# A graph layer on one core: the tail in half units with slots filled during the last product, and the first graph's adjacency turned by TensorE

## The chip, the cores and the metric

One core of a Trainium2 chip. The metric is the device time of one execution in microseconds (us), the median of several.

## What is computed

```python
def _L0_gnn_ref(x, adj, router_w, router_b, expert_w, bn_gamma, bn_beta):
    # x, adj: (16, 1024, 1024) f32; four experts' weights of 1024 x 1024
    scores = x.mean(axis=1) @ router_w + router_b
    top1 = jnp.argmax(scores, axis=-1)
    W = expert_w[top1]
    support = jnp.einsum('bnh,bhk->bnk', x, W)
    out = jnp.einsum('bnm,bmk->bnk', adj, support)
    ...  # batch-norm sums s, ss and counts over all graphs of one expert
    mean = s / cnt
    var = ss / cnt - mean * mean
    m = mean[top1][:, None, :]
    inv = jax.lax.rsqrt(var[top1][:, None, :] + BN_EPS)
    y = (out - m) * inv * bn_gamma[top1][:, None, :] + bn_beta[top1][:, None, :]
    return jax.nn.relu(y)
x = _layernorm(x + _L0_gnn_ref(x, adj, ...), axis=-1)
```

## The kernel before

Each of 16 graphs takes two products of 1024 x 1024 ("runs", adj first), each in seven Strassen-Winograd steps of 512 x 512, and each step in two pairs of blocks; every operand is split into a high and a low part, and three products of the parts are summed in PSUM. ScalarE makes the high parts, VectorE the sums and the low parts, and VectorE also turns adj (32 x 32 blocks, from loads cut to fit), which TensorE needs transposed. GpSimd's DMA queue sums x over its rows for the router: eight transfers of 512 KB per graph, for the first graph in four rounds of two. The result of every graph goes to a scratch in HBM, for batch norm needs the sums of all 16. In the tail ("units" of 512 rows, 32 in all; the last graph's two are still in SBUF and come first) the scratch and x are loaded into six slots, ScalarE applies batch norm and relu, TensorE turns the tiles, VectorE adds x and takes the statistics of the layer norm, ScalarE scales, and the unit is stored. A slot's scratch part is loaded again when its tiles are turned, its x part when the unit is stored.

Of the kernel before, what the change touches and what calls it, by code (L numbers as in the profile page):

```python
# [13 lines left out]
P = 128  # L14
# [19 lines left out]
def graph_layer(nc, x, adj, router_w, router_b, expert_w, bn_gamma, bn_beta, y):  # L34
# [19 lines left out]
    outT_units = outT.rearrange("b (c p) (j n) -> b j p c n", p=P, j=2)  # L54
    TILES = HALF // P
    x_units = x.rearrange("b (j t p) h -> (b j) p t h", j=2, p=P)
    y_units = y.rearrange("b (j t p) h -> (b j) p t h", j=2, p=P)

    with ExitStack() as whole:
# [26 lines left out]
        adj_first = [place(f"adj_first{i}", [P, QUADS, N // QUADS], ZT + i * 4 * KB) for i in range(C - RAWS)]  # L86
        bn_scratch = place("bn_scratch", [P, 2 * KB], RAW)


        SLOT_AT = (LSRC, ZT, SR, TR, ADJ, OUT)  # L90
        SLOTS = len(SLOT_AT)
        out_u = [place(f"out_u{s}", [P, C, HALF], o) for s, o in enumerate(SLOT_AT)]
        x_u = [place(f"x_u{s}", [P, TILES, H], o + 16 * KB) for s, o in enumerate(SLOT_AT)]
        x_last = [place(f"x_last{j}", [P, TILES, H], ADJ + j * 16 * KB) for j in range(2)]
# [10 lines left out]
        gamma_beta = sb("gamma_beta", [P, 2, E, C])  # L105
        minus_half = sb("minus_half", [P, E, HC])
        r_w = sb("r_w", [P, H // QUADRANT, SCORES])
# [8 lines left out]
        mean, var, mean_sq = (sb(n, [P, E, HC]) for n in ("mean", "var", "mean_sq"))  # L116
        ln_stats = place("ln_stats", [P, TILES, 2, 6], RAW)
        ln_var_eps = place("ln_var_eps", [P, TILES], RAW + 256)
        ln_mv = place("ln_mv", [P, TILES, 2], RAW + 320)
        ln_scale = [place(f"ln_scale{i}", [P, TILES], RAW + 384 + 32 * i) for i in range(SLOTS)]  # L120
        ln_shift = [place(f"ln_shift{i}", [P, TILES], RAW + 640 + 32 * i) for i in range(SLOTS)]

# [6 lines left out]
        def quarter(tile, i, j, u=None):  # L129

            chunks = slice(i * HC, (i + 1) * HC) if u is None else slice(i * HC + 2 * u, i * HC + 2 * u + 2)
            return tile[:, chunks, j * HALF:(j + 1) * HALF]

        def part(tile, u):
            return tile[:, 2 * u:2 * u + 2, :]

        def sums_of(b, c, k):
            return sums[:, bass.ds(b, 1), c, k:k + 1].rearrange("p a b -> p (a b)")
# [4 lines left out]
        xs = quarter(out, 0, 1)  # L143

# [7 lines left out]
        adj_first_in = [sem(f"adj_first_in{n}") for n in range(C - RAWS)]  # L152
        adj_late_in = [sem(f"adj_late_in{n}") for n in range(C - HC)]
# [13 lines left out]
        x_in = [sem(f"x_in{s}") for s in range(SLOTS)]  # L167
        x_last_in = [sem(f"x_last_in{j}") for j in range(2)]
        y_last_stored = [sem(f"y_last_stored{j}") for j in range(2)]
        y_stored = [sem(f"y_stored{s}") for s in range(SLOTS)]  # L170
        relu_done, tile_turned, tile_added, ln_taken, ln_aggregated, ln_var, ln_inverse, ln_ready, y_ready = (
            sem(n) for n in ("relu_done", "tile_turned", "tile_added", "ln_taken", "ln_aggregated", "ln_var",
                             "ln_inverse", "ln_ready", "y_ready"))
# [22 lines left out]


        PARTS = [slice(HC, C), slice(0, HC)]
        UNITS = 2 * (B - 1)
# [4 lines left out]
        def load_first_adj(queue, c, quadrants):  # L204
            tile, landed = (adj_raw[c], adj_in[c]) if c < RAWS else (adj_first[c - RAWS], adj_first_in[c - RAWS])
            for j in quadrants:
                queue.dma_start(tile[j * QUADRANT:(j + 1) * QUADRANT], adj_blocks[0, c, j]).then_inc(landed, 16)  # L207

        with nc.Block() as block:
            @block.sync  # L210
            def _(sp):
# [7 lines left out]
                for c in range(HC):  # L219
                    load_first_adj(sp, c, (0, 1))  # L220
                load_x(0, 0)
                for c in range(HC, C):
                    load_first_adj(sp, c, (0, 1))
                load_x(2, 0)
                load_x(3, 0)
                for j in range(QUADS):
                    sp.dma_start(r_w[j * QUADRANT:(j + 1) * QUADRANT, :, 0:E],
                                 router_w.rearrange("(k r) e -> r k e", r=QUADRANT)).then_inc(router_in, 16)
# [38 lines left out]

                sp.wait_ge(lo_ready, splits_after(last, 6, 1))
                for j in range(2):
                    sp.dma_start(x_last[j][:], x_units[2 * last + j]).then_inc(x_last_in[j], 16)  # L270

                def load_out(graph, j, s):
                    sp.dma_start(out_u[s][:], outT_units[graph, j]).then_inc(out_in[s], 16)

                def load_rows(unit, s):
                    sp.dma_start(x_u[s][:], x_units[unit]).then_inc(x_in[s], 16)

                for n in range(4):
                    sp.wait_ge(out_stored[n], 16 * B)
                sp.wait_ge(lo_ready, splits_after(last, ALL - 1, 1))  # L280
                for s in (0, 1):
                    load_out(s // 2, s % 2, s)
                    load_rows(s, s)
                sp.wait_ge(pairs_done, pairs_after(last, ALL - 2, 1))
                for s in (2, 3):
                    load_out(s // 2, s % 2, s)
                sp.wait_ge(pairs_done, pairs_after(last, ALL - 1, 1))
                for s in (2, 3):
                    load_rows(s, s)
                sp.wait_ge(y_last_stored[0], 16)  # L290
                load_out(2, 0, 4)
                sp.wait_ge(y_last_stored[1], 16)
                load_rows(4, 4)
                sp.wait_ge(tile_turned, 2 * TILES)
                load_out(2, 1, 5)
                load_rows(5, 5)
                with sp.Fori(0, UNITS // SLOTS - 1) as i:
                    for s in range(SLOTS):
                        sp.wait_ge(tile_turned, i * (SLOTS * TILES) + (2 + s + 1) * TILES)
                        load_out(i * 3 + (3 + s // 2), s % 2, s)  # L300
                        sp.wait_ge(y_stored[s], i * 16 + 16)
                        load_rows(i * SLOTS + (SLOTS + s), s)

            @block.gpsimd
            def _(pool):
# [40 lines left out]
                for n in range(len(PARTS)):  # L346
                    pool.wait_ge(bn_var, n + 1)
                    pool.tensor_tensor(var[:], var[:], minus_half[:], ALU.pow).then_inc(bn_inverse, 1)  # L348

                def inverse(unit, n):  # L350
                    pool.wait_ge(ln_var, unit + 1)
                    pool.tensor_tensor(ln_scale[n][:], ln_var_eps[:], minus_half[:, 0, 0:TILES],  # L352
                                       ALU.pow).then_inc(ln_inverse, 1)

                for j in range(2):
                    inverse(j, j)
                with pool.Fori(0, UNITS // SLOTS) as i:
                    for s in range(SLOTS):
                        inverse(i * SLOTS + (2 + s), s)

            @block.tensor
            def _(pe):
# [38 lines left out]

                pe.wait_ge(const_ready, 3)
                run_of(0, 0)
# [8 lines left out]
                def turn_unit(unit, rows_of):  # L412
                    pe.wait_ge(relu_done, unit + 1)
# [6 lines left out]
                for j in range(2):  # L420
                    turn_unit(j, lambda c, t: out[:, c, j * HALF + t * P:j * HALF + (t + 1) * P])
                with pe.Fori(0, UNITS // SLOTS) as i:
                    for s in range(SLOTS):
                        turn_unit(i * SLOTS + (2 + s), lambda c, t: out_u[s][:, c, t * P:(t + 1) * P])

            @block.scalar
            def _(act):
                for c in range(HC):
                    load_first_adj(act, c, (2, 3))
                load_x_block(act, 1, 0)  # L430
# [102 lines left out]
                for j, u in ((0, 0), (0, 1), (1, 0), (1, 1), (2, 0)):  # L533
                    prepare(0, j, u)
# [9 lines left out]
                for j in range(STEPS, ALL):  # L544
# [5 lines left out]
                    if j == STEPS + 5:  # L550
                        act.wait_ge(dve_evac, dve_evac_after(last, 1, 3))
                        for n in range(HC):
                            square(last, n)
# [340 lines left out]
```

## Time and profile before

| what | value |
|---|---|
| median of 3 runs | 2,981.66 us (2,980.22 to 2,982.64) |
| profiled execution | 2,983.94 us, span 2,982.2 us, mean granted clock 0.941 |
| busy share: TensorE, VectorE, ScalarE, GpSimd | 88%, 84%, 56%, 7% |
| product matmuls (three groups of 3,584) | 10,752, 390 ns each as recorded |
| DMA, whole span | 528.96 MB, 177 GB/s |
| tail loads and stores | 30 scratch and 30 x loads, 32 y stores, 2,048 KB each |
| GB/s in the last eight of 40 slices | 71, 245, 378, 414, 413, 412, 413, 313 |

The span is that of the profiled execution. Matmuls overlap, so their recorded lengths add to more than TensorE's time; a chain's length over its count gives the pace.

### The profile page before, as it was taken

The numbers are of one execution on the slowest core, as the hardware profiler recorded it, in microseconds if no ns is written. First come the engines' busy times: TensorE is split into PE (matmuls) and PEld (weight loads), VectorE is DVE, ScalarE is ACT, GpSimd is POOL, SyncE is SP. The second block draws the span as 40 slices with busy tenths as digits, with TensorE's granted clock in tenths as the row PEclk, the third lists the DMA queues.
The fourth block names the chain that finished last, engine by engine and source line by source line (L and its number), as shares of the span: only waits on it lengthen the run. The fifth ranks groups of instructions, "written<-read, shape, count | busy, mean of one in ns | idle before, by whom it ended". The sixth has DMA issues, their size and how long they took to land.

```text
span 2982.2 us, 36431 instructions
## 1 busy us (share of the span) xinstructions
PE 2626.2 (88%) x11779; PEld 2195.2 (74%) x11779; DVE 2519.0 (84%) x2741; ACT 1659.4 (56%) x1809; POOL 204.7 (7%) x194
## 2 busy tenths in 40 slices
PE   5999999999999999999999999999999994443332
PEld 3888888888888888888888888888888883443332
DVE  7798989898989898989898989898989875876675
ACT  2455554645464555454645464546464544886665
POOL 2101010000000000000000000000001000000000
PEclk9999999999999999999999999999999997766666
DMA  8454545454545464545454545454545316999997
GB/s 184 113 170 113 169 108 170 109 156 120 153 127 155 120 161 120 155 120 146 134 134 141 133 148 133 141 126 142 133 148 126 128 71 245 378 414 413 412 413 313
DMA packets 274140, 528.96 MB, mean 177 GB/s; under 512 B 18946, under 2 KB 83522, under 8 KB 274114
## 3 DMA queue, kind: packets, MB, share of 16 engines
q1 hardware_dynamic: 190834, 328.35, 34.5%
q0 software_dynamic: 33024, 68.17, 12.9%
q10 hardware_dynamic: 50256, 132.13, 11.5%
q8 instruction: 13, 0.21, 0.0%
q14 instruction: 13, 0.11, 0.0%
HBM read 398.56 MB, written 130.02 MB: 177 GB/s over the span
## 4 chain that ended last, share of the span: by engine, by line
PE 81%; issue 14%; DMA 2%; POOL 1%; DVE 1%; ACT 0%; SPq 0%; POOLq 0%; DVEq 0%
PE acc L370 81%; DMA out<-in_x 1%; POOL ln_scale L352 1%; DMA l<-in_x 1%; SPq L207 0%; POOL var L348 0%; ACT out L563 0%; DVE ln_stats L856 0%; ACT x_u L570 0%; DVE x_last L853 0%; ACT out L495 0%; DVE bn_scratch L827 0%; DVE zT L688 0%; POOL out L318 0%; DVE bn_scratch L813 0%
## 5 line engine op out<-in xcount | busy, mean ns | idle before, releaser
L370 PE MATMUL acc<-t_hi,s_hi 128*128 128x512 f32 x3584 | 1397.8, 390 | 37.8 <-DVE t_lo L665 26.0
L370 PE MATMUL acc<-t_lo,s_hi 128*128 128x512 f32 x3584 | 1397.0, 390 | 0.0
L370 PE MATMUL acc<-t_hi,s_lo 128*128 128x512 f32 x3584 | 1396.5, 390 | 0.0
L370 PEld LDWEIGHTS acc<-t_hi,s_hi 128*128 128x128 f32 x3584 | 674.2, 188 | 179.3 <-issue 25.4
L370 PEld LDWEIGHTS acc<-t_hi,s_lo 128*128 128x128 f32 x3584 | 674.4, 188 | 140.6
L370 PEld LDWEIGHTS acc<-t_lo,s_hi 128*128 128x128 f32 x3584 | 674.4, 188 | 140.1
L662 DVE TENSOR_TENSOR s_lo<-l,s_hi 128x1024 fp32r<-128x1024 f32 x384 | 468.1, 1219 | 254.8 <-ACT s_hi L458 253.8
L458 ACT ACTIVATE s_hi<-l 128x1024 fp32r<-128x1024 f32 x384 | 404.6, 1054 | 337.3 <-PE acc L370 326.4
L417 PE MATMUL acc<-ident,out_u 128*128 128x128 f32 x960 | 169.9, 360 | 266.1 <-ACT out_u L563 266.1
L417 PEld LDWEIGHTS acc<-ident,out_u 128*128 128x128 f32 x960 | 163.0, 195 | 273.2 <-issue 273.2
L477 ACT ACTIVATE t_hi<-zT 128x1024 fp32r<-128x1024 f32 x192 | 201.4, 1049 | 121.2 <-DVE zT L625 121.2
L609 DVE STREAM_TRANSPOSE adjT<-adj_raw 128x1024 f32<-128x1024 f32 x122 | 262.4, 2151 | 5.4 <-DMA adj_raw<-in_adj 5.4
L477 ACT ACTIVATE t_hi<-adjT 128x1024 fp32r<-128x1024 f32 x192 | 201.8, 1051 | 98.1 <-DVE adjT L625 98.1
L665 DVE TENSOR_TENSOR t_lo<-zT,t_hi 128x1024 fp32r<-128x1024 f32 x192 | 234.7, 1223 | 0.0
L665 DVE TENSOR_TENSOR t_lo<-adjT,t_hi 128x1024 fp32r<-128x1024 f32 x192 | 234.3, 1221 | 0.0
L563 ACT ACTIVATE out_u<-out_u,shift,scale 128x512 f32<-128x512 f32 x240 | 172.5, 801 | 92.7 <-DMA out_u<-outT_scratch 83.8
L458 ACT ACTIVATE s_hi<-s_sum 128x1024 fp32r<-128x1024 f32 x64 | 68.0, 1062 | 263.0 <-DVE s_sum L625 263.0
L499 ACT ACTIVATE zT<-acc 128x2048 f32<-128x2048 f32 x80 | 149.8, 1872 | 113.0 <-PE acc L370 113.0
L853 DVE TENSOR_TENSOR x_u<-x_u,acc 128x1024 f32<-128x1024 f32 x120 | 145.0, 1208 | 75.2 <-DMA x_u<-in_x 59.7
L499 ACT ACTIVATE out<-acc 128x2048 f32<-128x2048 f32 x64 | 120.7, 1887 | 152.7 <-PE acc L370 152.7
L318 POOL DMA_DIRECT2D out<-in_x x111 | 118.3, 1075 | 636.9 <-DMA out<-in_x 618.4
L570 ACT ACTIVATE x_u<-x_u,ln_shift,ln_scale 128x1024 f32<-128x1024 f32 x120 | 139.2, 1230 | 35.1 <-DVE ln_shift L866 35.1
(86 smaller groups left out, 1719.4 us busy)
## 6 DMA issues: line engine op xcount, KB each, us to landing
out<-in_x POOLq DMA_DIRECT2D x128, 512.0 KB, 5.6
l<-in_L_gnn_expert_w SPq DMA_DIRECT2D x64, 1024.0 KB, 5.5
l<-in_x SPq DMA_DIRECT2D x63, 1024.0 KB, 6.1
adj_raw<-in_adj SPq DMA_DIRECT2D x484, 128.0 KB, 4.1
outT_scratch<-out ACTq DMA_DIRECT2D x60, 1024.0 KB, 5.4
out_u<-outT_scratch SPq DMA_DIRECT2D x30, 2048.0 KB, 25.1
x_u<-in_x SPq DMA_DIRECT2D x30, 2048.0 KB, 31.2
out_y<-x_u ACTq DMA_DIRECT2D x30, 2048.0 KB, 14.1
```

Source lines behind the costliest of these rows:

```text
L318: pool.dma_start(into, x_rows[b, c], accum_op=ALU.add).then_inc(x_summed, 16)
L370: last = pe.matmul(acc[bank_set][:, i, :], st[q][:, t, rows], mv[q][:, t, :], start=(first and t == 0 and n == 0), stop=(close and t == 1 ...
L417: last = pe.transpose(tile_ps[t][:, c * P:(c + 1) * P], rows_of(c, t), ident[:])
L458: act.activation(s_hi[q][:], source, ACT.Copy).then_inc(hi_ready, 1)
L477: act.activation(t_hi[q][:], source, ACT.Copy).then_inc(hi_ready, 1)
L499: act.activation(quarter(dest, i2, j2), acc[(run + s) % 2][:], ACT.Copy).then_inc(act_evac, 1)
L563: last = act.activation(unit_out(c), unit_out(c), ACT.Relu, bias=shift[:, graph, c:c + 1], scale=scale[:, graph, c:c + 1])
L570: last = act.activation(rows[:, t, :], rows[:, t, :], ACT.Identity, bias=ln_shift[n][:, t:t + 1], scale=ln_scale[n][:, t:t + 1])
L609: dve.transpose(adjT[:, :, c * P:(c + 1) * P].rearrange("p c (i r) -> p c i r", r=QUADRANT), raw[:].rearrange("p i (r c) -> p c i r", r=QU ...
L662: dve.tensor_tensor(s_lo[q][:], source, s_hi[q][:].bitcast(F32), ALU.subtract).then_inc(lo_ready, 1)
L665: dve.tensor_tensor(t_lo[q][:], source, t_hi[q][:].bitcast(F32), ALU.subtract).then_inc(lo_ready, 1)
L853: dve.tensor_tensor(rows[:, t, :], rows[:, t, :], tile_ps[t], ALU.add).then_inc(tile_added, 1)
```

## The change

The first graph's adj is loaded in whole rows, eight tiles of 512 KB split between two queues, with the first x block in two halves between them; TensorE turns the tiles into PSUM, six before the first pair and two after it, and VectorE (four tiles) and ScalarE (four) copy them to adjT. The first graph's x sums go into four lanes, so eight transfers make two rounds, and VectorE waits for them after step 1 instead of step 0. The router's weights come as rows and are turned on VectorE.

In the tail every scratch load, x load and store is cut in two. The first two slots are put where blocks of the last product come free, and their loads wait for steps 3 to 6 of it instead of its last step. The sums of the first 15 graphs are added up during the last product, the last graph's squares are taken by quarters (the last one on VectorE), and the last graph's own factors are made first, the others' after its first rows. Relu, layer norm and store go by halves of a unit, and GpSimd makes the shift beside the scale.

```diff
+        SLOTS = 6
+        out_pieces = [(quarter(zT, 0, 1), quarter(zT, 0, 0)), (quarter(zT, 1, 0), quarter(zT, 1, 1))]
+        out_pieces += [[place(f"out_piece{o}_{i}", [P, HC, HALF], o + i * 8 * KB)[:] for i in range(2)]
+                       for o in (SR, TR)]
+        out_pieces += [(quarter(out, 0, j), quarter(out, 1, j)) for j in range(2)]
+        X_AT = ((LSRC, LSRC + 16 * KB), (LSRC + 24 * KB, LSRC + 8 * KB), (SR + 16 * KB, SR + 24 * KB),
+                (TR + 16 * KB, TR + 24 * KB), (ADJ, ADJ + 8 * KB), (ADJ + 16 * KB, ADJ + 24 * KB))
+        x_pieces = [[place(f"x_piece{s}_{h}", [P, 2, H], o) for h, o in enumerate(pair)] for s, pair in enumerate(X_AT)]
...
+        first_lanes = [xs[:, 0:2, :], xs[:, 2:4, :], quarter(out, 0, 0, 0), quarter(out, 0, 0, 1)]
...
-        def load_first_adj(queue, c, quadrants):
-            tile, landed = (adj_raw[c], adj_in[c]) if c < RAWS else (adj_first[c - RAWS], adj_first_in[c - RAWS])
-            for j in quadrants:
-                queue.dma_start(tile[j * QUADRANT:(j + 1) * QUADRANT], adj_blocks[0, c, j]).then_inc(landed, 16)
+        def load_first_adj(queue, c):
+            queue.dma_start(adj_first[c][:], adj[0, c * P:(c + 1) * P, :]).then_inc(adj_first_in[c], 16)
+        def flip_tile(c):
+            return tile_ps[c if c < HC else 2 + c % 2]
+        def flipped(c):
+            return flip_tile(c).rearrange("p (c n) -> p c n", c=C)
...
-                for c in range(HC):
-                    load_first_adj(sp, c, (0, 1))
-                load_x(0, 0)
-                for c in range(HC, C):
-                    load_first_adj(sp, c, (0, 1))
-                load_x(2, 0)
-                load_x(3, 0)
+                load_first_adj(sp, 0)
+                load_first_adj(sp, 2)
+                sp.dma_start(L[0][:, 0:2, :], x_blocks[0, 0, 0, :, 0:2]).then_inc(x_first_in, 16)
+                load_first_adj(sp, 4)
+                load_first_adj(sp, 6)
+                for n in (1, 2, 3):
+                    load_x(n, 0)
...
-                sp.wait_ge(lo_ready, splits_after(last, ALL - 1, 1))
-                for s in (0, 1):
-                    load_out(s // 2, s % 2, s)
-                    load_rows(s, s)
+                for s, h, step in ((0, 0, 3), (0, 1, 4), (1, 0, 5), (1, 1, 6)):
+                    sp.wait_ge(lo_ready, splits_after(last, STEPS + step, 1))
+                    load_out(0, s, s, h)
+                    load_rows(2 * s + h, s, h)
                 sp.wait_ge(pairs_done, pairs_after(last, ALL - 2, 1))
                 for s in (2, 3):
-                    load_out(s // 2, s % 2, s)
+                    for i in range(2):
+                        load_out(1, s % 2, s, i)
                 sp.wait_ge(pairs_done, pairs_after(last, ALL - 1, 1))
                 for s in (2, 3):
-                    load_rows(s, s)
-                sp.wait_ge(y_last_stored[0], 16)
-                load_out(2, 0, 4)
-                sp.wait_ge(y_last_stored[1], 16)
-                load_rows(4, 4)
-                sp.wait_ge(tile_turned, 2 * TILES)
-                load_out(2, 1, 5)
-                load_rows(5, 5)
-                with sp.Fori(0, UNITS // SLOTS - 1) as i:
+                    for h in range(2):
+                        load_rows(2 * s + h, s, h)
+                for s in (4, 5):
+                    sp.wait_ge(tile_turned, (s - 3) * TILES)
+                    for i in range(2):
+                        load_out(2, s % 2, s, i)
+                    for h in range(2):
+                        sp.wait_ge(y_stored[s][h], 16)
+                        load_rows(2 * s + h, s, h)
+                with sp.Fori(0, CYCLES - 1) as i:
                     for s in range(SLOTS):
                         sp.wait_ge(tile_turned, i * (SLOTS * TILES) + (2 + s + 1) * TILES)
-                        load_out(i * 3 + (3 + s // 2), s % 2, s)
-                        sp.wait_ge(y_stored[s], i * 16 + 16)
-                        load_rows(i * SLOTS + (SLOTS + s), s)
+                        for n in range(2):
+                            load_out(i * 3 + (3 + s // 2), s % 2, s, n)
+                        for h in range(2):
+                            sp.wait_ge(y_stored[s][h], i * 16 + (32 if s > 3 else 16))
+                            load_rows(i * (2 * SLOTS) + (2 * SLOTS + 2 * s + h), s, h)
...
-                pool.wait_ge(adj_first_in[HC - RAWS - 1], 64)
-                for c in range(HC, C):
-                    for j in (2, 3):
-                        pool.dma_start(adj_first[c - RAWS][j * QUADRANT:(j + 1) * QUADRANT],
-                                       adj_blocks[0, c, j]).then_inc(adj_late_in[c - HC], 16)
-                pool.wait_ge(l_in[2], 16)
+                pool.wait_ge(l_in[3], 16)
                 for c in range(C):
-                    sum_rows(0, c, xs[:, 2 * (c % 2):2 * (c % 2) + 2, :], c // 2 * 32 if c > 1 else None)
+                    sum_rows(0, c, first_lanes[c % 4], 64 if c >= 4 else None)
...
+                def scale_and_shift(n, s, h):
+                    two = slice(2 * h, 2 * h + 2)
+                    pool.wait_ge(ln_var, n * 2 + (h + 1))
+                    pool.tensor_tensor(ln_scale[s][:, two], ln_var_eps[s][:, two], minus_half[:, 0, 0:2],
+                                       ALU.pow).then_inc(ln_scaled, 1)
+                    pool.wait_ge(ln_scaled, n * 2 + (h + 1))
+                    pool.tensor_tensor(ln_shift[s][:, two], ln_minus_mean[s][:, two], ln_scale[s][:, two],
+                                       ALU.mult).then_inc(ln_ready, 1)
...
+                def flip(c):
+                    rows = adj_first[c][:].rearrange("n (p c) -> n c p", c=C)
+                    pe.wait_ge(adj_first_in[c], 16)
+                    if HC <= c < HC + 2:
+                        pe.wait_ge(adj_turned, c - 1)
+                    if c >= HC + 2:
+                        pe.wait_ge(late_turned, c - HC - 1)
+                    for m in range(C):
+                        last = pe.transpose(flip_tile(c)[:, m * P:(m + 1) * P], rows[:, m, :], ident[:])
+                    last.then_inc(adj_flipped, 1)
+                def flip_late(s, u):
+                    if (s, u) == (0, 1):
+                        flip(C - 2)
+                        flip(C - 1)
+                    if (s, u) == (1, 0):
+                        pe.wait_ge(late_turned, HC)
                 pe.wait_ge(const_ready, 3)
-                run_of(0, 0)
+                for c in range(C - 2):
+                    flip(c)
+                run_of(0, 0, flip_late)
...
+                    by_rows = isinstance(n, int) and n == 0
                     for t in range(TILES):
-                        pe.wait_ge(tile_added, unit * TILES + (t + 1))
+                        pe.wait_ge(tile_added, n * TILES + (t + 1))
                         for c in range(C):
-                            last = pe.transpose(tile_ps[t][:, c * P:(c + 1) * P], rows_of(c, t), ident[:])
+                            if by_rows and t % 2 == 0 and c == 0:
+                                pe.wait_ge(relu_done, t // 2 + 1)
+                            if not by_rows and t == 0 and c % HC == 0:
+                                pe.wait_ge(relu_done, n * 2 + (c // HC + 1))
+                            last = pe.transpose(tile_ps[t][:, c * P:(c + 1) * P],
+                                                out_pieces[s][c // HC][:, c % HC, t * P:(t + 1) * P], ident[:])
...
+                def take_flipped(c):
+                    act.wait_ge(adj_flipped, c + 1)
+                    act.activation(adjT[:, :, c * P:(c + 1) * P], flipped(c), ACT.Copy).then_inc(late_turned, 1)
+                for j, c in ((0, HC), (1, HC + 2)):
+                    prepare(0, j, 0)
+                    prepare(0, j, 1)
+                    take_flipped(c)
+                    take_flipped(c + 1)
...
+                    for n, (done_at, i, j2) in enumerate(((STEPS + 2, 0, 0), (STEPS + 4, 1, 1), (STEPS + 5, 1, 0))):
+                        if j == done_at:
+                            act.wait_ge(dve_evac, dve_evac_after(last, 1, n + 1))
+                            square_last(n, i, j2)
...
+                def normalise_and_store(n, s, h, pair):
+                    act.wait_ge(ln_ready, n * 2 + (h + 1))
+                    for t in range(2):
+                        row = x_pieces[s][h][:, t, :]
+                        last = act.activation(row, row, ACT.Identity, bias=ln_shift[s][:, 2 * h + t:2 * h + t + 1],
+                                              scale=ln_scale[s][:, 2 * h + t:2 * h + t + 1])
                     last.then_inc(y_ready, 1)
-                    act.wait_ge(y_ready, unit + 1)
-                    act.dma_start(dest, rows[:]).then_inc(stored, 16)
-                def relu_last(j):
-                    relu(lambda c: out[:, c, j * HALF:(j + 1) * HALF], B - 1)
-                def relu_slot(i, s):
-                    relu(lambda c: out_u[s % SLOTS][:, c, :], i * 3 + s // 2, (out_in[s % SLOTS], i * 16 + (s // SLOTS + 1) * 16))
-                act.wait_ge(bn_ready, len(PARTS))
-                relu_last(0)
-                relu_last(1)
-                normalise_and_store(0, x_last[0], 0, y_units[UNITS], y_last_stored[0])
-                relu_slot(0, 0)
-                normalise_and_store(1, x_last[1], 1, y_units[UNITS + 1], y_last_stored[1])
-                with act.Fori(0, UNITS // SLOTS - 1) as i:
+                    act.wait_ge(y_ready, n * 2 + (h + 1))
+                    act.dma_start(y_pairs[pair], x_pieces[s][h][:]).then_inc(y_stored[s][h], 16)
...
+                act.wait_ge(bn_ready, 1)
+                for h in range(2):
+                    rows = slice(2 * h * P, 2 * (h + 1) * P)
+                    relu_last(4, 0, rows)
+                    relu_last(4, 1, rows).then_inc(relu_done, 1)
+                for h in range(2):
+                    relu_last(5, h).then_inc(relu_done, 1)
+                    normalise_and_store(0, 4, h, 4 * last + h)
+                act.wait_ge(bn_ready, 2)
+                for h in range(2):
+                    relu_piece(0, 0, h)
+                    normalise_and_store(1, 5, h, 4 * last + 2 + h)
...
-                    turn(c, adj_raw[c] if c < RAWS else adj_first[c - RAWS],
-                         (adj_in[c], 64) if c < RAWS else (adj_first_in[c - RAWS], 64))
+                    dve.wait_ge(adj_flipped, c + 1)
+                    dve.tensor_copy(adjT[:, :, c * P:(c + 1) * P], flipped(c)).then_inc(adj_turned, 1)
                 for j in range(2):
                     for u in range(2):
                         take_lo(0, j, u)
-                for c in range(HC, C):
-                    dve.wait_ge(adj_late_in[c - HC], 32)
-                    turn(c, adj_first[c - RAWS], (adj_first_in[c - RAWS], 32))
                 sum_blocks(0, 1, 0)
                 sum_blocks(0, 1, 1)
+                dve.wait_ge(late_turned, HC)
+                dve.sem_inc(adj_turned, HC)
                 prepare(0, 2, 0)
...
-                    if j == 0:
+                    if j == 1:
+                        place_router()
                         share_out(0)
...
+                def square_last():
+                    for c in range(HC):
+                        if c < HC - 1:
+                            dve.wait_ge(last_copied, c + 1)
+                        else:
+                            dve.wait_ge(act_evac, act_evac_after(B - 1, 1, 5))
+                        half_row = out[:, c, HALF:N]
+                        last = dve.scalar_tensor_tensor(out=last_junk[c][:], in0=half_row, scalar=1.0, in1=half_row,
+                                                        op0=ALU.mult, op1=ALU.mult, accum_out=last_sums[:, 1, c, 1:2])
+                    then(last)
+                    dve.wait_ge(squared, (B - 1) * C + (LAST_SQUARES + 1))
...
+                def moments_of_last():
+                    then(dve.tensor_tensor(last_total[:], last_sums[:, :, :, 0], last_sums[:, :, :, 1], ALU.add))
+                    then(dve.tensor_tensor(of_last[:, 0:2], of_last[:, 0:2], last_total[:], ALU.add))
+                    moments(of_last[:, 0:2], dve.tensor_scalar(of_last[:, 0:2], of_last[:, 0:2], last_count[:], None,
+                                                               ALU.mult), last_sq[:])
...
+                    if j == STEPS + 3:
+                        totals_before()
+                square_last()
+                moments_of_last()
+                moments_of_experts()
+                factors_of_last()
...
+                def add_and_measure(n, s, h, landed):
+                    dve.wait_ge(x_in[s][h], landed)
+                    for t in (2 * h, 2 * h + 1):
+                        row = x_pieces[s][h][:, t % 2, :]
+                        dve.wait_ge(tile_turned, n * TILES + (t + 1))
+                        dve.tensor_tensor(row, row, tile_ps[t], ALU.add).then_inc(tile_added, 1)
+                        dve.wait_ge(tile_added, n * TILES + (TILES + t + 1))
                         for half in range(2):
-                            last = dve.bn_stats(ln_stats[:, t, half, :], rows[:, t, half * BANK:(half + 1) * BANK])
+                            last = dve.bn_stats(ln_stats[h][:, t % 2, half, :], row[:, half * BANK:(half + 1) * BANK])
                         last.then_inc(ln_taken, 1)
-                    dve.wait_ge(ln_taken, unit * TILES + TILES)
+                    dve.wait_ge(ln_taken, n * TILES + (2 * h + 2))
                     dve.sem_inc(carried, 1)
-                    for t in range(TILES):
-                        last = dve.bn_aggr(ln_mv[:, t, :], ln_stats[:, t].rearrange("p a s -> p (a s)"))
+                    for t in (2 * h, 2 * h + 1):
+                        last = dve.bn_aggr(ln_mv[s][:, t, :], ln_stats[h][:, t % 2].rearrange("p a s -> p (a s)"))
                     last.then_inc(ln_aggregated, 1)
-                    dve.wait_ge(ln_aggregated, unit + 1)
-                    dve.tensor_scalar(ln_var_eps[:], ln_mv[:, :, 1], LN_EPS, None, ALU.add).then_inc(ln_var, 1)
-                    dve.wait_ge(ln_inverse, unit + 1)
-                    dve.scalar_tensor_tensor(out=ln_shift[n][:], in0=ln_mv[:, :, 0], scalar=-1.0, in1=ln_scale[n][:],
-                                             op0=ALU.mult, op1=ALU.mult).then_inc(ln_ready, 1)
-                for j in range(2):
-                    add_and_measure(j, x_last[j], (x_last_in[j], 16), j)
-                with dve.Fori(0, UNITS // SLOTS) as i:
+                    dve.wait_ge(ln_aggregated, n * 2 + (h + 1))
+                    two = slice(2 * h, 2 * h + 2)
+                    dve.tensor_scalar(ln_minus_mean[s][:, two], ln_mv[s][:, two, 0], -1.0, None, ALU.mult)
+                    dve.tensor_scalar(ln_var_eps[s][:, two], ln_mv[s][:, two, 1], LN_EPS, None, ALU.add).then_inc(ln_var, 1)
```

## Rows read from the trace of the kernel before

**Rows 1.** Timeline, the first product matmul: start us, length us, engine, line, operation.

```profile
21.86 0.77 PE L370 MATMUL acc<-t_hi,s_hi 128*128 128x512 f32 x1 [21.86 <-DVE t_lo L665]
```

**Rows 2.** Chain of waits that ended last, in order of time: start us, length us, what.

```profile
60.55 7.40 DMA out<-in_x
...
75.26 2358.64 PE acc L370 x10392
2434.49 46.15 PE acc L370 x203
```

**Rows 3.** Stretches of the tail: length, engines' busy us, TensorE clock, DMA share, GB/s.

```profile
2470.00:2480.00 10.00, 10.00 (x46) 8.27 (x45) 2.52 (x8) 3.96 (x7) 0.00 (x0) 1.00 1.04 405
...
2520.00:2530.00 10.00, 2.91 (x16) 2.27 (x15) 8.59 (x17) 4.35 (x4) 1.01 (x1) 0.60 0.00 0
...
2900.00:2950.00 50.00, 15.95 (x96) 15.25 (x96) 35.38 (x60) 32.65 (x39) 3.02 (x3) 0.68 1.03 413
2950.00:2982.00 32.00, 5.84 (x32) 5.61 (x32) 14.06 (x28) 13.55 (x15) 2.02 (x2) 0.61 0.45 183
```

More of the change, by code:

```diff
@@ L1 @@
+import math
 from contextlib import ExitStack
@@ L115, in graph_layer, with small @@
         per_count = sb("per_count", [P, E])
[L116 to L121, printed above, removed]
+        small_at = [RAW + 6 * KB]
+        def small(name, shape):
+            size = 4 * math.prod(shape[1:])
+            small_at[0] += -(-size // 32) * 32
+            return place(name, shape, small_at[0] - -(-size // 32) * 32)
+        by_expert_of = small("by_expert_of", [P, 4, E, C])
+        totals, gamma_beta = by_expert_of[:, 0:2], by_expert_of[:, 2:4]
+        mean, var = by_expert_of[:, 0], by_expert_of[:, 1]
+        of_last = small("of_last", [P, 4, C])
+        last_sums, last_total = small("last_sums", [P, 2, C, 2]), small("last_total", [P, 2, C])
+        last_sq = small("last_sq", [P, C])
+        last_count = small("last_count", [P, 1])
+        last_scale, last_shift = small("last_scale", [P, C]), small("last_shift", [P, C])
+        ln_stats = [small(f"ln_stats{h}", [P, 2, 2, 6]) for h in range(2)]
+        ln_mv = [small(f"ln_mv{s}", [P, TILES, 2]) for s in range(SLOTS)]
+        ln_mean_etc = small("ln_mean_etc", [P, 4, SLOTS, TILES])
+        ln_minus_mean, ln_var_eps, ln_scale, ln_shift = ([ln_mean_etc[:, k, s, :] for s in range(SLOTS)] for k in range(4))
+        assert small_at[0] <= RAW + 8 * KB
         acc = [whole.enter_context(nc.psum_tensor(f"acc{i}", [P, HC, BANK], F32)) for i in range(2)]
@@ L127, in graph_layer @@
         p_choice = acc[0][:, HC - 1, 0:B]
[L129 to L135, printed above, removed]
         def sums_of(b, c, k):
+            if isinstance(b, int) and b == B - 1:
+                return last_sums[:, 0, c, k:k + 1]
             return sums[:, bass.ds(b, 1), c, k:k + 1].rearrange("p a b -> p (a b)")
@@ L266, in _, with load_out, load_rows @@
                                  table.rearrange("e (c p) -> (e c) p", p=P)).then_inc(gb_in, 16)
+                def load_out(graph, j, s, i):
+                    sp.dma_start(out_pieces[s][i], outT_blocks[graph, i, j]).then_inc(out_in[s], 16)
+                def load_rows(pair, s, h):
+                    sp.dma_start(x_pieces[s][h][:], x_pairs[pair]).then_inc(x_in[s][h], 16)
                 sp.wait_ge(lo_ready, splits_after(last, 6, 1))
                 for j in range(2):
-                    sp.dma_start(x_last[j][:], x_units[2 * last + j]).then_inc(x_last_in[j], 16)
@@ L272, in load_out @@
[L272 to L276, printed above, removed]
+                    for h in range(2):
+                        load_rows(4 * last + 2 * j + h, 4 + j, h)
                 for n in range(4):
                     sp.wait_ge(out_stored[n], 16 * B)
-                sp.wait_ge(lo_ready, splits_after(last, ALL - 1, 1))
@@ L441, in prepare @@
                     r = zT if run else adjT
-                    if s == 0:
+                    if s == 0 and isinstance(b, int) and b == 0 and j == 0 and u == 0:
+                        act.wait_ge(x_first_in, 16)
+                    elif s == 0:
                         act.wait_ge(l_in[0], l_landed(b, run))
@@ L496, in evacuate @@
                                                   accum_out=sums_of(b, c, 1))
+                            if isinstance(b, int) and c < HC - 1:
+                                last.then_inc(last_copied, 1)
                         last.then_inc(act_evac, 1)
@@ L567, in normalise_and_store @@
-                def normalise_and_store(unit, rows, n, dest, stored):
-                    act.wait_ge(ln_ready, unit + 1)
-                    for t in range(TILES):
-                        last = act.activation(rows[:, t, :], rows[:, t, :], ACT.Identity,
-                                              bias=ln_shift[n][:, t:t + 1], scale=ln_scale[n][:, t:t + 1])
-                    last.then_inc(y_ready, 1)
-                    act.wait_ge(y_ready, unit + 1)
-                    act.dma_start(dest, rows[:]).then_inc(stored, 16)
@@ new lines, in relu_last, with relu_piece @@
+                def relu_last(s, i, cols=slice(0, HALF)):
+                    chunks = slice(i * HC, (i + 1) * HC)
+                    return relu(out_pieces[s][i], cols, last_scale[:, chunks], last_shift[:, chunks])
+                def relu_piece(i, s, n):
+                    if n == 0:
+                        act.wait_ge(out_in[s], i * 32 + 32)
+                        act.sem_inc(carried, 1)
+                    graph, chunks = i * 3 + s // 2, slice(n * HC, (n + 1) * HC)
+                    relu(out_pieces[s][n], slice(0, HALF), scale[:, graph, chunks],
+                         shift[:, graph, chunks]).then_inc(relu_done, 1)
@@ L602, in _ @@
+                for s in range(SLOTS):
+                    for h in range(2):
+                        act.wait_ge(y_stored[s][h], 16 * (CYCLES + (1 if s > 3 else 0)))
             @block.vector
@@ new lines, in _, with totals_before @@
+                is_last = is_expert[:, :, B - 1]
+                count_of = per_count[:].unsqueeze(1).unsqueeze(3).to_broadcast([P, 2, E, C])
+                def totals_before():
+                    G = B - 1
+                    products = bn_scratch[:, 0:E * G * C].rearrange("p (e b c) -> p e b c", e=E, b=G)
+                    of_graph = is_expert[:, :, 0:G].unsqueeze(3).to_broadcast([P, E, G, C])
+                    dve.wait_ge(squared, G * C + 1)
+                    then(dve.tensor_tensor(sums[:, 0:G, :, 0], sums[:, 0:G, :, 0], sums[:, 0:G, :, 1], ALU.add))
+                    for m, k in ((0, 0), (1, 2)):
+                        then(dve.tensor_tensor(products, sums[:, 0:G, :, k].unsqueeze(1).to_broadcast([P, E, G, C]),
+                                               of_graph, ALU.mult))
+                        then(dve.tensor_reduce(totals[:, m], products.rearrange("p e b c -> p e c b"), AX_X, ALU.add))
+                    own = bn_scratch[:, 0:4 * E * C].rearrange("p (k e c) -> p k e c", k=4, e=E)
+                    then(dve.tensor_tensor(own, by_expert_of[:],
+                                           is_last.unsqueeze(1).unsqueeze(3).to_broadcast([P, 4, E, C]), ALU.mult))
+                    then(dve.tensor_reduce(of_last[:], own.rearrange("p k e c -> p k c e"), AX_X, ALU.add))
+                    then(dve.tensor_tensor(bn_scratch[:, 0:E], per_count[:], is_last, ALU.mult))
+                    then(dve.tensor_reduce(last_count[:], bn_scratch[:, 0:E], AX_X, ALU.add))
@@ new lines, in square_last @@
+                def square_last():
+                    for c in range(HC):
+                        if c < HC - 1:
[7 more added lines that the diff above has]
+                    dve.wait_ge(squared, (B - 1) * C + (LAST_SQUARES + 1))
@@ new lines, in moments_of_experts @@
+                def moments_of_experts():
+                    products = bn_scratch[:, 0:2 * E * C].rearrange("p (m e c) -> p m e c", m=2, e=E)
+                    then(dve.tensor_tensor(products, last_total[:].unsqueeze(2).to_broadcast([P, 2, E, C]),
+                                           is_last.unsqueeze(1).unsqueeze(3).to_broadcast([P, 2, E, C]), ALU.mult))
+                    then(dve.tensor_tensor(totals, totals, products, ALU.add))
+                    moments(totals, dve.tensor_tensor(totals, totals, count_of, ALU.mult), products[:, 0])
@@ new lines, in factors_of_last, with factors_of_graphs @@
+                def factors_of_last():
+                    dve.wait_ge(bn_inverse, 1)
+                    then(dve.tensor_tensor(last_scale[:], of_last[:, 1], of_last[:, 2], ALU.mult))
+                    then(dve.tensor_tensor(last_shift[:], of_last[:, 0], last_scale[:], ALU.mult))
+                    dve.tensor_tensor(last_shift[:], of_last[:, 3], last_shift[:], ALU.subtract).then_inc(bn_ready, 1)
+                def factors_of_graphs():
+                    dve.wait_ge(bn_inverse, 2)
+                    then(dve.tensor_tensor(var, var, gamma_beta[:, 0], ALU.mult))
+                    then(dve.tensor_tensor(mean, mean, var, ALU.mult))
+                    then(dve.tensor_tensor(mean, gamma_beta[:, 1], mean, ALU.subtract))
+                    products = bn_scratch[:].rearrange("p (b c e) -> p b c e", e=E, b=B)
+                    expert_of = is_expert[:].rearrange("p e b -> p b e").unsqueeze(2).to_broadcast([P, B, C, E])
```

210 lines of the change are left out of this document (94 added, 116 removed).

## The prediction

> Two stages bound the kernel where the change acts: the first graph, where TensorE waits for data, and the tail, where transfers wait for their slots and then run at a full 413 GB/s [rows 3].
>
> First graph. TensorE starts at 21.86 us and runs without a stall only from 75.26 us, right after the fourth round of x sums [rows 1, 2]. From there the chain holds 10,595 matmuls in 2,404.8 us, 227 ns each [rows 2], so 157 of the 10,752 were done before: 35.6 us of work in 53.4 us. About 18 us are lost. Loading adj by rows and turning it on TensorE should let products start near 17 us (an estimate: the same first blocks, in larger packets); two rounds of sums instead of four, waited for one step later, should end before TensorE needs them. I allow 4 us for turning and a slow start: products end at 17 + 4 + 2,440.7 = 2,462 us instead of 2,480.6 [rows 2]. Gain 19 us.
>
> Tail. 92 transfers of 2.1 MB are 193 MB, 467 us at 413 GB/s. Before, loads start near 2,470 us, so about 4.3 MB (10 us) are in when the products end; nothing moves from 2,520 to 2,530, and the last 32 us run at 183 GB/s [rows 3]. 501.6 us follow the products: 457 of transfer, 45 lost. After, about 12.6 MB (30 us) are in early, leaving 437 us. The shorter statistics and half units cut the idle stretch to about 15 us and the drain to about 11 (estimates): 463 us. Gain 38 us. DMA in the steady part and VectorE's work per unit stay.
>
> The strongest way to no gain: twice as many half-size transfers run 10% slower over the tail, which costs 44 us, while the late turns hold TensorE as long as the sums did: 2,988 us.
>
> I predict 2,925 us, between 2,910 and 2,944; faster 0.96, same 0.02, slower 0.02.

## The result and the profile after

| | before | after |
|---|---|---|
| median of 4 runs | 2,981.56 us | 2,929.19 us (2,928.88 to 2,929.61) |
| ratio | 1 | 0.9825, 95% interval 0.9808 to 0.9842 |
| span of the profiled execution | 2,982.2 us | 2,927.2 us |
| first product matmul | 21.86 us | 15.83 us |
| last product matmul ends | 2,483.78 us | 2,457.13 us |
| from there to the end | 498.4 us | 470.1 us |

The change is faster by 52.4 us. The two spans differ by 55.0 us (the profiled execution of before was 2.4 us longer than its median): 26.6 us up to the end of the products, 28.3 us behind it.

The timeline of TensorE after, which answers to [rows 1]; the third line is the last product matmul.

```profile
14.02 2.06 PE L452 MATMUL acc<-ident,adj_first 128*128 128x128 f32 x16 [3.12 <-DMA adj_first<-in_adj]
15.83 0.48 PE L411 MATMUL acc<-t_hi,s_hi 128*128 128x512 f32 x1
...
2456.74 0.39 PE L411 MATMUL acc<-t_hi,s_lo 128*128 128x512 f32 x1
```

The last product matmul of before, from its timeline: it starts 2.8 us behind the end of the chain's product piece in [rows 2].

```profile
2483.39 0.39 PE L370 MATMUL acc<-t_hi,s_lo 128*128 128x512 f32 x1
```

The chain of waits after, which answers to [rows 2]. No round of x sums stands in it, and the wait before 45.77 us is short: by the stretches TensorE is idle 0.64 us from 40 to 50 us.

```profile
3.37 16.16 DMA l<-in_x
...
45.77 2361.50 PE acc L411 x10416
2407.85 44.05 PE acc L411 x193
2451.90 5.34 issue
```

The stretches of the tail after, columns as in [rows 3]. The queues run at 211 GB/s and more while the last product still runs, are half idle from 2,470 to 2,500 us, then keep 413, and the last 27 us run at under half of it.

```profile
2430.00:2440.00 10.00, 10.00 (x46) 8.29 (x45) 8.57 (x13) 5.79 (x5) 0.00 (x0) 1.00 0.58 211
...
2460.00:2470.00 10.00, 1.51 (x7) 1.54 (x8) 3.33 (x17) 5.69 (x12) 7.08 (x2) 0.50 0.94 378
2470.00:2480.00 10.00, 5.05 (x31) 4.24 (x29) 9.00 (x17) 7.16 (x11) 1.52 (x2) 0.84 0.43 141
2480.00:2490.00 10.00, 4.74 (x28) 4.50 (x28) 9.45 (x16) 5.62 (x7) 0.89 (x2) 0.66 0.76 279
2490.00:2500.00 10.00, 1.89 (x9) 1.50 (x10) 7.03 (x16) 9.22 (x12) 1.79 (x4) 0.68 0.77 249
2500.00:2510.00 10.00, 5.27 (x29) 4.79 (x27) 9.57 (x15) 6.47 (x8) 0.89 (x2) 0.67 1.03 403
...
2600.00:2700.00 100.00, 45.91 (x240) 42.40 (x238) 77.44 (x144) 75.56 (x87) 12.50 (x28) 0.66 1.03 413
...
2900.00:2910.00 10.00, 4.28 (x19) 3.88 (x20) 5.08 (x11) 8.59 (x10) 0.89 (x2) 0.50 0.32 127
2910.00:2920.00 10.00, 1.67 (x15) 1.43 (x13) 8.79 (x18) 2.37 (x2) 1.55 (x3) 0.84 0.45 181
```

How a slot comes free: first the relu of the last graph, then the tiles are turned and the slot's scratch part is loaded again (SPq), and the first store leaves (ACTq). Timeline of before:

```profile
2505.63 11.39 ACT L563 ACTIVATE out<-out,shift,scale 128x512 f32<-128x512 f32 x16 [14.18 <-DVEq L831]
...
2530.32 0.40 ACTq L574 DMA_DIRECT2D out_y<-x_last  x1
...
2536.93 0.37 SPq L273 DMA_DIRECT2D out_u<-outT_scratch  x1
```

And of after:

```profile
2464.31 10.79 ACT L646 ACTIVATE out<-out,last_shift,last_scale 128x256 f32<-128x256 f32 x20 [4.64 <-DVE last_shift L965]
...
2474.74 0.92 SPq L303 DMA_DIRECT2D out<-outT_scratch  x2
...
2480.35 0.40 ACTq L671 DMA_DIRECT2D out_y<-x_piece  x1
```

Counted from the end of the products, the relu starts 7.2 us behind it instead of 21.9, the first slot is loaded again after 17.6 us instead of 53.2, and the first store leaves after 23.2 us instead of 46.5.

### The profile page after: what moved, and what is told of

It is laid out like the page before. It is cut to its first block, busy times and chain, and to the rows that moved or that the text cites. A ratio compares the mean times of both kernels' runs of the same rounds, so it can differ in the third digit from the quotient of the medians.

```text
span 2927.2 us, 37111 instructions
## 1 busy us (share of the span) xinstructions
PE 2639.8 (90%) x11843; PEld 2203.1 (75%) x11843; DVE 2517.5 (86%) x2808; ACT 1668.2 (57%) x1829; POOL 227.3 (8%) x282
## 4 chain that ended last, share of the span: by engine, by line
PE 83%; SPq 9%; DVE 3%; ACT 2%; DMA 2%; issue 1%; POOL 0%; ACTq 0%; DVEq 0%; POOLq 0%
PE acc L411 82%; SPq L306 6%; SPq L303 3%; ACT x_piece L667 1%; DMA out<-outT_scratch 1%; DVE x_piece L1007 1%; DVE ln_stats L1010 1%; DMA l<-in_x 1%; ACT out L646 0%; ACT zT L646 0%; PE acc L484 0%; DMA out_y<-x_piece 0%; DVE l L723 0%; POOL ln_mean_etc L388 0%; DVE s_lo L760 0%
## 5 line engine op out<-in xcount | busy, mean ns | idle before, releaser
L1007 DVE TENSOR_TENSOR x_piece<-x_piece,acc 128x1024 f32<-128x1024 f32 x128 | 154.9, 1210 | 90.3 <-PE acc L484 90.1
L667 ACT ACTIVATE x_piece<-x_piece,ln_mean_etc 128x1024 f32<-128x1024 f32 x128 | 151.4, 1230 | 65.9 <-POOL ln_mean_etc L391 65.9
L1010 DVE BATCH_NORM_STATS2 ln_stats<-x_piece 128x6 f32<-128x512 f32 x256 | 164.7, 685 | 4.4
L484 PE MATMUL acc<-ident,out 128*128 128x128 f32 x384 | 71.4, 365 | 102.9 <-ACT out L646 102.9
L723 DVE TENSOR_TENSOR l<-l,l 128x1024 f32<-128x1024 f32 x128 | 149.9, 1212 | 0.0
```

What stands on the lines that cost most here:

```text
L667: last = act.activation(row, row, ACT.Identity, bias=ln_shift[s][:, 2 * h + t:2 * h + t + 1], scale=ln_scale[s][:, 2 * h + t:2 * h + t + 1])
L723: dve.tensor_tensor(dest, a, c, op).then_inc(combined, 1)
L1007: dve.tensor_tensor(row, row, tile_ps[t], ALU.add).then_inc(tile_added, 1)
L1010: last = dve.bn_stats(ln_stats[h][:, t % 2, half, :], row[:, half * BANK:(half + 1) * BANK])
```

## The experiments

Each took 3 rounds beside the kernel before (medians 2,979.9 and 2,980.0 us). The edits are to the changed kernel unless another is named; `...` marks lines left out. The changed kernel did not run again beside them, and the kernel before was 1.6 us faster here than in the rounds of the result, so a cost taken against 2,929.19 us may be too small by about that.

**The first slots filled late** (fill_late).

```diff
                 for s, h, step in ((0, 0, 3), (0, 1, 4), (1, 0, 5), (1, 1, 6)):
-                    sp.wait_ge(lo_ready, splits_after(last, STEPS + step, 1))
+                    sp.wait_ge(lo_ready, splits_after(last, ALL - 1, 1))
```

> The changed kernel, with the loads of the first two slots (8.4 MB) put back to the last step of the last product. Byte theory, the prediction's: what is loaded before the products end shortens the transfer time that follows. In the changed kernel 11.9 MB are in by then, in the kernel before 5.9 MB; 6.0 MB at 413 GB/s are 14.6 us, so about 2,944 us. Slot theory: all six slots are full long before the first unit leaves one, and then the queues stand idle; loads that come later only fill that idle time (14 us of it between 2,470 and 2,500 us in the changed kernel's trace), and the bytes behind the first release stay the same. So 2,929 to 2,932 us.

Measured: 2,931.42 us, 0.9837 (0.9821 to 0.9854). Filling early is worth 2.2 us (about 4 with the remark above), not 14.6. The stretches of this run show where the rest went: the late loads fill the stretch that was half idle. As many bytes follow the products here as in the kernel before (187.4 and 187.2 MB by the traces), yet 472.2 us follow them instead of 498.4: the tail's gain is almost all time in which the queues had stood idle.

```profile
2470.00:2480.00 10.00, 5.87 (x32) 5.14 (x30) 8.72 (x17) 7.16 (x12) 1.53 (x2) 0.67 1.05 400
2480.00:2490.00 10.00, 5.37 (x28) 5.13 (x28) 9.48 (x15) 5.86 (x7) 0.89 (x2) 0.58 1.03 409
2490.00:2500.00 10.00, 1.88 (x8) 1.48 (x9) 7.29 (x17) 8.97 (x12) 1.78 (x4) 0.59 1.04 413
```

**The last graph's factors last** (factors_late).

```diff
-                act.wait_ge(bn_ready, 1)
+                act.wait_ge(bn_ready, 2)
...
-                    if j == STEPS + 3:
-                        totals_before()
                 square_last()
+                totals_before()
                 moments_of_last()
                 moments_of_experts()
+                factors_of_graphs()
                 factors_of_last()
...
-                        if (n, h) == (0, 0):
-                            factors_of_graphs()
```

> The changed kernel, with the totals of the first 15 graphs added up behind the last product and the last graph's factors made behind all the others', as before. The relu of the last graph then starts about 15 us later (5.5 us of totals, 1.5 + 5.4 + 4.2 us of the other factors and 0.6, less what overlaps), at about 2,479 instead of 2,464 us. Slot theory: the first release of a slot is what the tail hangs on, so the end moves with it: 2,929 plus 10 to 15, about 2,941 us. Rival: the tail is transfer-bound over 400 us and the slots' data lie ready, so units catch up at their own pace and most of the delay is hidden: under 2,933 us.

Measured: 2,942.87 us, 0.9875 (0.9858 to 0.9891): 13.7 us. Little of the delay is hidden. Its timeline has the relu 15.6 us later, and the slot's load 16.2 us:

```profile
2479.94 10.80 ACT L646 ACTIVATE out<-out,last_shift,last_scale 128x256 f32<-128x256 f32 x20 [19.59 <-DVE last_shift L965]
2490.90 0.92 SPq L303 DMA_DIRECT2D out<-outT_scratch  x2
```

Its stretches from 2,470 to 2,490 us, with all slots full and none released, move nothing:

```profile
2470.00:2480.00 10.00, 0.00 (x0) 0.00 (x0) 4.51 (x10) 0.06 (x1) 4.93 (x1) 0.50 0.00 2
2480.00:2490.00 10.00, 5.59 (x26) 5.25 (x27) 3.75 (x5) 10.00 (x20) 0.00 (x0) 0.51 0.00 0
```

**The x sums as before** (sums_as_before).

```diff
-                    sum_rows(0, c, first_lanes[c % 4], 64 if c >= 4 else None)
+                    sum_rows(0, c, first_lanes[c % 2], c // 2 * 32 if c > 1 else None)
...
-                    if j == 1:
+                    if j == 0:
                         place_router()
                         share_out(0)
```

> The changed kernel, with the first graph's x sums in two lanes and four rounds again, and waited for after step 0 again; adj and x come as in the change. If the sums were the main cause of the first graph's loss: four rounds from 25.3 us take about 37 us, as before, VectorE is held until about 70 us, and TensorE, which runs out of prepared blocks at about 50 us, waits about 20 us: about 2,949 us. Rival: what cost the time was the late, finely cut adj and x loads, and with those gone the sums are soon enough: at most 2,932 us, and the start 6 us earlier is most of the gain.

Measured: 2,945.04 us, 0.9887 (0.987 to 0.9903): 15.9 us. About 20 us were expected; the four rounds were quicker than in the kernel before (32.4 us instead of 37.3). VectorE waits for the sums and TensorE for VectorE; from the timeline:

```profile
57.48 1.23 DVE L803 TENSOR_TENSOR out<-out 128x1024 f32<-128x1024 f32 x1 [7.30 <-DMA out<-in_x]
...
64.40 0.80 PE L411 MATMUL acc<-t_hi,s_hi 128*128 128x512 f32 x1 [12.38 <-DVE zT L786]
```

TensorE's wait in the kernel before, right behind its fourth round of sums:

```profile
75.26 0.79 PE L370 MATMUL acc<-t_hi,s_hi 128*128 128x512 f32 x1 [11.81 <-DVE zT L688]
```

**The first graph alone** (first_graph_alone): the kernel before with lines of this kind and nothing of the new tail.

```diff
-                run_of(0, 0)
+                for c in range(C - 2):
+                    flip(c)
+                run_of(0, 0, flip_late)
...
-                    if j == 0:
+                    if j == 1:
+                        place_router()
                         share_out(0)
```

> The kernel before with the first graph's part of the change alone (adj by rows turned by TensorE, the first x block in halves, sums in four lanes, the router's weights by rows); the tail is the old one. By the two traces the products end 26.6 us earlier in the changed kernel, and nothing in the tail depends on it: 2,981.6 less 26.6, about 2,955 us. Rival: part of the tail's gain is owed to the start, or part of the start's is lost in the old tail, and the parts do not add: under 2,950 or over 2,960 us.

Measured: 2,958.15 us, 0.9927 (0.9911 to 0.9944): 21.8 us faster than before, a gain 3 to 5 us smaller than expected. Its last product matmul, from the timeline, ends 25.8 us earlier than in the trace of before, but that traced execution took 2,983.94 us, 4.0 more than the median beside this run. 498.1 us follow it, as before (498.4), so the tail owes nothing to the earlier end of the products.

```profile
2457.57 0.39 PE L374 MATMUL acc<-t_hi,s_lo 128*128 128x512 f32 x1
```

**Whole units** (whole_units).

```diff
-                            if by_rows and t % 2 == 0 and c == 0:
-                                pe.wait_ge(relu_done, t // 2 + 1)
-                            if not by_rows and t == 0 and c % HC == 0:
-                                pe.wait_ge(relu_done, n * 2 + (c // HC + 1))
+                            if t == 0 and c == 0:
+                                pe.wait_ge(relu_done, n * 2 + 2)
...
-                def normalise_and_store(n, s, h, pair):
-                    act.wait_ge(ln_ready, n * 2 + (h + 1))
+                def normalise_and_store(n, s, pair):
+                    act.wait_ge(ln_ready, n * 2 + 2)
...
```

> The changed kernel, but TensorE turns a unit only when both halves have their relu, and ScalarE scales and stores both halves only when both have their factors; transfers stay cut in two. Slot theory: the first tiles are turned about 4 us later, the first slot is loaded again 3 us later, the first store leaves 7 us later, and behind the last loads half a unit more stands in a row, about 3 us: 2,929 plus 5 to 9, about 2,936 us; the 400 us between, bound by transfers at 413 GB/s, do not change. Rival: the halves do nothing, since both ends hang on the transfers and on the factors alone: at most 2,931 us.

Measured: 2,941.04 us, 0.9866 (0.9849 to 0.9882): 11.9 us, more than the 5 to 9 expected. The first load comes 4.7 us later, but the first store 16 us, not 7: it now waits for four tiles, with the other graphs' factors between them on VectorE. Timeline and stretches of this run:

```profile
2479.44 0.92 SPq L303 DMA_DIRECT2D out<-outT_scratch  x2
...
2496.33 0.92 ACTq L670 DMA_DIRECT2D out_y<-x_piece  x2
```

```profile
2470.00:2480.00 10.00, 7.20 (x39) 7.23 (x40) 4.93 (x7) 8.30 (x14) 0.00 (x0) 0.56 0.00 2
2480.00:2490.00 10.00, 4.51 (x26) 3.87 (x25) 9.34 (x17) 0.00 (x0) 1.52 (x2) 0.78 0.58 210
2490.00:2500.00 10.00, 0.58 (x3) 0.18 (x1) 9.61 (x19) 7.24 (x8) 1.78 (x4) 0.50 0.28 111
```

By 2,550 us this run has moved 5.0 MB less than the changed kernel, 12.1 us at 413 GB/s, of the 13.5 us by which the two traces differ in span. So nearly all of the loss lies at the tail's start; its 2,600 to 2,880 us run at 413 GB/s.

**The scratch released late** (release_late).

```diff
                     sp.wait_ge(tile_turned, (s - 3) * TILES)
+                    for h in range(2):
+                        sp.wait_ge(y_stored[s][h], 16)
                     for i in range(2):
                         load_out(2, s % 2, s, i)
                     for h in range(2):
-                        sp.wait_ge(y_stored[s][h], 16)
                         load_rows(2 * s + h, s, h)
```

> The changed kernel, but the scratch loads of the two slots in which the last graph's rows lie wait until those rows are stored, as before, instead of until they are turned. Slot theory: 4.2 MB start some 15 to 20 us later (first load at about 2,493 instead of 2,474.7 us), in a stretch in which the queues are half idle; the idle stretch grows by at most the 10 us that 4.2 MB take at 413 GB/s: 2,934 to 2,939 us. Rival: the stores alone set how fast slots come free, and the scratch loads find their place later: at most 2,931 us.

Measured: 2,936.01 us, 0.985 (0.9834 to 0.9867): 6.8 us, with the first load at 2,493.76 us and 107 GB/s from 2,480 to 2,490 us. That is inside the range that the slot theory gave.

## Why the prediction was right, and where its sum was not

The forecast was 2,925 us, between 2,910 and 2,944, and the kernel took 2,929.19 instead of 2,981.56 us: the direction and the two sources were right. That the number is so near is in part luck, for the first graph gave more than forecast and the tail less. The main cause of the 52.4 us is two waits that ended sooner: TensorE's wait for the router's sums of x in the first graph (with the sums put back alone the kernel is 15.9 us slower), and the queues' wait, behind the products, for the first slot of the ring in SBUF to come free (17.6 us instead of 53.2; with one of its three causes undone the kernel is 13.7, 11.9 or 6.8 us slower).

**First graph: 19 us forecast, 21.8 measured** with this part alone put into the kernel before (25.8 by the traces, of which 4.0 are that the traced execution of before was longer than the median beside it). The step said that 18 us were lost before 75 us, that products would start at 17 us instead of 21.86, and that 4 us would go to turning adj and a slow start. Products started at 15.83 us, and from then to 45.77 us only about 2.7 us were lost (120 matmuls at 227 ns in 29.9 us), most of them at the last two turns, which take 1.94 us. The loss of before was misread by about 3 us: the product piece in the chain of waits ends at 2,480.64 us, but the last product matmul ends at 2,483.78, since the chain passes from there to "issue". So 144 matmuls, not 157, were done by 75.26 us, and nearer 21 than 18 us were lost. With the sums put back to four rounds, waited for after step 0, the changed kernel took 2,945.04 us: TensorE waited 12.38 us for VectorE, which waited for the sums (11.81 us in the kernel before). So 15.9 us of the gain hang on the sums. The other 6 us (nearer 12 by the traces, where products end at 2,483.8 us before, 2,472.1 with the sums put back and 2,457.1 after) go with the start, 6.0 us earlier, and with two waits of TensorE for VectorE, 3.05 us at 46 and 1.11 us at 57 us in the kernel before, which are gone also when the sums are put back.

**Tail: 38 us forecast, 28.3 by the traces** (about 30 by the times: 52.4 less 21.8). The step counted bytes: with 12.6 MB in when the products end instead of 4.3, 437 us of transfer would follow instead of 457, and the idle stretch and the drain would shrink to 15 and 11 us. The count was near (11.9 MB, 5.9 before), but the 20 us put down to it were not its doing. With the first two slots' loads put back to the last step, only 5.7 MB were in, and the kernel took 2,931.42 us: 2.2 us (some 4 if the 1.6 us are added by which the kernel before was faster in those rounds) for 6.2 MB that need 15 us at 413 GB/s. There are six slots. Once they are full the queues wait for the first one to come free, and late loads only fill that wait. What counts is how soon after the products the first unit gives up its slot: 17.6 us instead of 53.2, the first store 23.2 us instead of 46.5. Undone one at a time, its parts cost the following; the last column is the time at 413 GB/s that the queues lost between the end of the products and 2,560 us, by the rates of each trace (15.1 us in the changed kernel, 27.3 before).

| undone in the changed kernel | time | cost | lost by the queues |
|---|---|---|---|
| the last graph's factors made before the others' and the totals made during the product | 2,942.87 us | 13.7 us | 29.5 us |
| relu, layer norm and store by halves | 2,941.04 us | 11.9 us | 26.5 us |
| scratch loads when the tiles are turned, not when the rows are stored | 2,936.01 us | 6.8 us | 22.8 us |
| early fill of the first two slots | 2,931.42 us | 2.2 us | 2.3 us |

They come to 34.6 us, more than the tail's gain, for the first three all add to one idle stretch. The last row shows the next limit: with the loads late the queues hardly stand idle, so a release still sooner could pay only together with the early fill (not tried).

**The drain: 11 us forecast, 16.6 measured.** The drain is the time at full rate that is lost behind the last loads, in the last 27 us. It was 17.8 us before (the last 32 us, at 183 of 413 GB/s). Halves hardly shorten it. ScalarE's timeline shows the relu that waits for the last scratch load, in before

```profile
2948.53 5.75 ACT L563 ACTIVATE out_u<-out_u,shift,scale 128x512 f32<-128x512 f32 x8 [4.37 <-DMA out_u<-outT_scratch]
```

and after:

```profile
2898.21 2.93 ACT L646 ACTIVATE out<-out,shift,scale 128x512 f32<-128x512 f32 x4 [5.10 <-DMA out<-outT_scratch]
```

From there to the end it is 33.7 us before, 29.0 after and 31.9 with whole units put back, for both halves still pass relu, turning, sum, statistics, scaling and store behind that load. This is the term of the sum that was mis-sized. The other two came out (181.1 MB behind the products are 438.6 us, 437 forecast; the idle stretch lost 14.8 us from 2,457 to 2,500 us, 15 forecast), but they trade against each other: with the loads late there are 15 us more of transfer and 13 us less of idling.

**The rival did not come.** It said that twice as many half-size transfers would run 10% slower over the tail, and that the late turns of adj would hold TensorE as long as the sums had. Half-size transfers run at 413 to 414 GB/s in the steady part, as whole ones did, and the late turns take 1.94 us. The Trainium skill, in "DMA: Bandwidth & Descriptors", section Bandwidth, gives 435 GB/s as the ceiling of the 16 ports. The trace agrees: 413 GB/s with a DMA share above 1 is as good as full, so finer pieces could gain only at the two ends.

What is left open: how the first graph's 6 us divide between the row loads, the turning on TensorE and the split x block was not tried apart, nor how the sums' 15.9 us divide between the four lanes and the later wait. In the tail, the squares by quarters and GpSimd's making of the shift were not undone alone.

## What to carry to other kernels

Loading ahead into a ring of slots pays only up to the point where the ring is full; from there the first release sets the pace, so shorten the way from the last result to the first freed slot (the next unit's factors first, halves, release at the last read) before loading earlier. To test which of the two it is, put the early loads back and see whether the end moves or only the idle stretch fills. Take the end of a stage from its last instruction in the timeline, not from the end of a piece in the chain of waits.

## What the runs showed of the hardware

TensorE's granted clock was down after the wait for the sums. In the stretch from 70 to 80 us of the kernel before (length, busy us of the engines, then the TensorE clock, the DMA share and GB/s) it was 0.50, that is 1.2 GHz; in the changed kernel, which does not wait there, it was 1.00, 2.4 GHz:

```profile
70.00:80.00 10.00, 4.74 (x11) 3.77 (x12) 9.81 (x10) 3.63 (x4) 2.90 (x3) 0.50 0.16 53
```

```profile
70.00:80.00 10.00, 10.00 (x46) 8.29 (x45) 8.57 (x10) 4.90 (x5) 1.06 (x1) 1.00 0.73 217
```

After 11.81 us without a matmul, the next 14 began about 0.43 us apart, up to 81.39 us, and from then on 0.23 us: the wait cost about 3 us beyond its length.

Two stretches at the start, 10 to 20 us, before and then after:

```profile
10.00:20.00 10.00, 0.00 (x0) 0.00 (x0) 5.03 (x4) 1.74 (x2) 4.59 (x8) 1.00 1.09 287
```

```profile
10.00:20.00 10.00, 6.88 (x42) 5.98 (x42) 7.27 (x7) 6.28 (x7) 0.00 (x0) 1.00 1.04 405
```

The DMA engines were as busy (1.09 and 1.04), but moved 287 GB/s in before, where adj comes in runs of 1 KB for 32 partitions at a time, and 405 GB/s after, with rows of 4 KB for all 128. Both stretches hold x loads too; from 3 to 10 us, when 1,757 of the 2,020 packets of before are of 1 KB, it moved 268 GB/s, and the changed kernel 374. The Trainium skill, "DMA: Bandwidth & Descriptors", names 512 B as the least size for line rate (property table at its head). The trace differs at 1 KB, but run length and partitions changed together, so which of them did it is not shown.

GpSimd's power operation costs by the column: 0.70 us for 128x2, 1.01 us for 128x4, 1.67 us for 128x8, 2.94 us for 128x16 and 5.43 us for 128x32. That is one reason why making the last graph's eight factors ahead of the 32 for all experts brings the relu forward.
